# Experts' rows packed into pages that carry over between chunks, with outputs added in device memory

## The edit

Rows of an expert now fill pages of 256 across chunks: a page left open by one chunk is filled on by the next one. Only full pages are computed as a chunk comes in, 128 in all, and at the end 8 last pages, one for each expert, whose empty places GpSimd fills with rows of zero weight: 136 blocks. By the new plan 93 of them run beside graph iterations (3 to 4 in one from iteration 11 on, 8 in each of iterations 28 to 30, 4 in iteration 31) and 43 after the last one. Each scattered row carries 4 more numbers (token, first choice, two for the weight), so that a block knows its tokens and weights. There is no store of `ys`, no gather and no combining: the residual is written to the output, ScalarE weighs the block's output, and GpSimd adds it to the output rows in device memory with two accumulating indirect transfers, after those of the block before have landed. The working out of slots has 64 steps on VectorE for a chunk, before 31.

```diff
-CHUNK_GROUPS = (6, 6, 6, 6, 6, 2)
+CHUNK_GROUPS = (6, 6, 6, 6, 4, 2, 2)
 BS = 256
-SCATTER_GROUPS = 3
-TAIL_BLOCKS = 8
-GATHER_LAG = 6
-RES_AHEAD = 4
+SCATTER_GROUPS = 2
+KEEP = 4
 FREE = 2
+RING = 8
+EXTRA = 4
...
-            nb = ng * GB * P * 2 // BS + NE - 1
-            self.chunks.append((g, ng, n, nb))
-            g, n = g + ng, n + nb
+            g += ng
+            sure.append(2 * g * GB * P // BS - (NE - 1 if g < NG else 0))
         assert g == NG
-        self.blocks = n
-        self.nb_max = max(c[3] for c in self.chunks)
+        self.full = sure[-1]
+        g = 0
+        for c, ng in enumerate(CHUNK_GROUPS):
+            self.chunks.append((g, ng, sure[c], sure[c + 1] - sure[c]))
+            g += ng
+        self.last = len(self.chunks) - 1
+        self.chunks.append((NG, 0, self.full, NE))
+        self.blocks = n = self.full + NE
+
+        self.entries = []
+        for c, (g0, ng, n0, nb) in enumerate(self.chunks[:-1]):
+            self.entries.append((max(n0, 0), min(2 * (g0 + ng) * GB * P // BS, self.full)))
+        self.nb_max = max(max(c[3] for c in self.chunks), max(b - a for a, b in self.entries), self.chunks[-2][3] + NE)
         self.nt_max = max(c[1] for c in self.chunks) * GB
         self.chunk_of = [c for c, (_, _, _, nb) in enumerate(self.chunks) for _ in range(nb)]
         self.chunk_of_group = [c for c, (_, ng, _, _) in enumerate(self.chunks) for _ in range(ng)]
...
             left = ready - n
             later = [a for a in self.avail if a > it]
-            if it > NG:
-                k = min(left, TAIL_BLOCKS)
+            if it >= NG - 1:
+                k = left if it == NG else min(left, KEEP)
             elif later:
...
             def load_rows(n):
+                know(n)
                 if n >= 2:
                     sp.wait_ge(S["bT"], n - 1)
-                sp.dma_start(xb[:, n % 2, :, :], block_rows(xs_dram, n)).then_inc(S[f"rows{n % 2}"], 16)
+                    sp.wait_ge(S["weight"], weights_done(n - 2))
+                sp.dma_start(xb[:, n % 2, :, :].rearrange("p t d -> p (t d)").unsqueeze(1),
+                             xs_dram[bass.ds(known[n][2], 1), :, :].rearrange("a p f -> p a f")).then_inc(S[f"rows{n % 2}"], 16)
...
+            def add_block(n):
+
+
+                c = plan.chunk_of[n]
+                if n == plan.chunks[c][2]:
+                    pool.wait_ge(S["res_out"], 16 * (plan.chunks[c][0] + plan.chunks[c][1]))
+                pool.wait_ge(S["yw"], BT * (n + 1))
+                if n >= 1:
+                    pool.wait_ge(S["added"], 16 * BT * n)
+                for t in range(BT):
+                    pool.indirect_dma_start(out_rows, bass.IndirectOffsetOnAxis(ap=target[:, n % RING, t:t + 1], axis=0),
+                                            yb[:, n % RING, t, :], None, compute_op=ALU.add).then_inc(S["added"], 16)
+
+            def fill_empty(e):
+
+                pool.wait_ge(S["rf"], RF_SLOT)
+                for t in range(2):
+                    pool.indirect_dma_start(xs_rows, bass.IndirectOffsetOnAxis(ap=empty_slot[:, e, t:t + 1], axis=0),
+                                            empty[:, t, :], None, bounds_check=NBLK * BS - 1, oob_is_err=False).then_inc(S["empty"], 16)
...
+                if it <= NG:
+                    for m in plan.at(plan.run, q):
+                        add_block(m)
...
+            def after_groups(it):
+                blocks = plan.at(plan.run, it)
+                for k, m in enumerate(blocks):
+                    if k >= 1:
+                        add_block(m - 1)
+
+                    if SLOTS_AT <= k < SLOTS_AT + 2 * plan.chunks[LAST][1]:
+                        h = k - SLOTS_AT
+                        scatter(plan.chunks[LAST][0] + h // 2, ((0, 1), (2, 3))[h % 2])
+                    elif 0 <= k - SLOTS_AT - 2 * plan.chunks[LAST][1] < NE:
+                        fill_empty(k - SLOTS_AT - 2 * plan.chunks[LAST][1])
+                add_block(plan.blocks - 1)
...
+            def weigh(n):
+                act.wait_ge(S["yb"], n + 1)
+                for t in range(BT):
+                    act.activation(yb[:, n % RING, t, :], yb[:, n % RING, t, :], ACT.Copy,
+                                   scale=row_weight[:, n % RING, t:t + 1]).then_inc(S["yw"], 1)
...
+            def row_targets(m):
+
+                k, c = plan.row_of(m), min(plan.chunk_of[m], LAST)
+                r, w0 = m % RING, weights_done(m - 1)
+                if m < plan.chunks[c][2] + 2:
+                    dve.wait_ge(S["rc"], RC * c + RC_BIAS)
+                if m >= RING:
+                    dve.wait_ge(S["added"], 16 * BT * (m - RING + 1))
+                dve.tensor_scalar(target[:, r, :], xb[:, m % 2, :, D], -1.0, None, ALU.add).then_inc(S["target"], 1)
+                dve.tensor_scalar(first_choice[:, r, :], xb[:, m % 2, :, D + 1], rev_of[:, k:k + 1], -2.0, ALU.is_equal, ALU.mult).then_inc(S["weight"], 1)
+                dve.wait_ge(S["weight"], w0 + 1)
+                dve.scalar_tensor_tensor(out=row_weight[:, r, :], in0=first_choice[:, r, :], scalar=1.0, in1=xb[:, m % 2, :, D + 3],
+                                         op0=ALU.add, op1=ALU.mult).then_inc(S["weight"], 1)
+                dve.wait_ge(S["weight"], w0 + 2)
+                dve.tensor_tensor(row_weight[:, r, :], row_weight[:, r, :], xb[:, m % 2, :, D + 2], ALU.add).then_inc(S["weight"], 1)
+                if may_lack(m):
+                    dve.wait_ge(S["weight"], w0 + 3)
+                    dve.tensor_scalar(row_weight[:, r, :], row_weight[:, r, :], valid[:, k:k + 1], None, ALU.mult).then_inc(S["weight"], 1)
...
             def block_out(n, src):
                 dve.wait_ge(S["bY"], n + 1)
                 dve.wait_ge(S[f"b2_{n % 2}"], 16 * uses(n, 2))
-                if n >= 2:
-                    dve.wait_ge(S[f"ys{n % 2}"], 16 * (n // 2))
-                dve.tensor_tensor(yb[:, n % 2, :, :], src[:, :].rearrange("p (t d) -> p t d", t=BT),
+                if n >= RING:
+                    dve.wait_ge(S["added"], 16 * BT * (n - RING + 1))
+                dve.tensor_tensor(yb[:, n % RING, :, :], src[:, :].rearrange("p (t d) -> p t d", t=BT),
                                   b2_in[:, n % 2, :].unsqueeze(1).broadcast_to([P, BT, D]), ALU.add).then_inc(S["yb"], 1)
...
-            def combine(u):
-                g, b = u // GB, u % GB
-                if b == 0:
-                    dve.wait_ge(S[f"res{g % 4}"], 16 * uses(g, 4))
-                dve.wait_ge(S[f"yg{u % 4}"], 32 * uses(u, 4))
-                dve.scalar_tensor_tensor(out=res[:, g % 4, b, :], in0=yg[:, u % 4, 0, :], scalar=weight[:, 0, u:u + 1],
-                                         in1=res[:, g % 4, b, :], op0=ALU.mult, op1=ALU.add).then_inc(S["part2"], 1)
-                dve.wait_ge(S["part2"], u + 1)
-                dve.scalar_tensor_tensor(out=res[:, g % 4, b, :], in0=yg[:, u % 4, 1, :], scalar=weight[:, 1, u:u + 1],
-                                         in1=res[:, g % 4, b, :], op0=ALU.mult, op1=ALU.add).then_inc(S["sum"], 1)
```

More of the change, by code:

```diff
@@ L50, in __init__ @@
         for c, (g0, ng, _, _) in enumerate(self.chunks):
+            if ng == 0:
+                self.avail.append(self.avail[-1])
+                continue
             last = g0 + ng - 1
             self.route[last + 1] = c
+            if c == self.last:
+                self.avail.append(NG)
+                continue
             it = max(last + 2, free)
@@ L78, in __init__ @@
             n, it = n + k, it + 1
[L81 to L128, removed]
+        self.iterations = NG + 1
+        assert self.it_of[-1] == NG
     def row_of(self, n):
@@ L227, in gnn_moe_kernel @@
     NBLK, NTM, NBM = plan.blocks, plan.nt_max, plan.nb_max
[L228 to L233, removed]
+    DX = D + EXTRA
+    LAST = plan.last
+    TOKENS = NG * GB * P
+    HALF_OPEN = (BS - 1) / 2 / BS
+    ROUND = 12582912.0
+    OUTSIDE = 1048576.0
+    xs_dram = nc.dram_tensor("xs", [NBLK, P, BT * DX], F32, kind="Internal").ap()
+    xs_rows = xs_dram.rearrange("a p (t d) -> (a p t) d", t=BT)
+    out_rows = out.rearrange("b n d -> (b n) d")
     xn2_dram = nc.dram_tensor("xn2d", [NG, P, GB * D], F32, kind="Internal").ap()
@@ L255, in gnn_moe_kernel @@
         rev = sb("rev", [P, NE])
-        chunk_tiles = sorted({c[1] * GB for c in plan.chunks})
+        chunk_tiles = sorted({c[1] * GB for c in plan.chunks[:-1]})
         first_tile = {nt: sb(f"first_tile{nt}", [P, NE, nt]) for nt in chunk_tiles}
-        first_expert = sb("first_expert", [P, NE])
-        slots_no = sb("slots_no", [P, NBM])
+        first_expert = sb("first_expert", [P, 2, NE])
+        expert_no = sb("expert_no", [P, NE])
+        page_no = sb("page_no", [P, plan.full])
+        token_no = sb("token_no", [P, NG * GB])
         ROWS = 2 * NJ + 2 * KC * NE
@@ L394, in scattered, with weights_done, may_lack @@
             return [16 * 2 * GB * len([g for g in range(last) if g % 3 == s]) for s in range(3)]
```

(202 more changed lines are left out.)

266 lines of the change are left out of this document (151 added, 115 removed), and 2 rows, old and new, of the table S.

## What the kernel has to compute

```python
x = x + gnn(layernorm(x), adj, eps, W1, b1, rms_weight, W2, b2)
t = layernorm(x)
rw, re = top_k(softmax(t @ router_w.T), 2); rw = rw / rw.sum(-1)
x = x + t + sum over the two e of rw[e] * (gelu(t @ w1[e] + b1[e]) @ w2[e] + b2[e])
```

## The kernel as it stood

| | us |
|---|---|
| median of 3 runs | 1876.15 (1871.89 to 1876.43) |
| the profiled execution, its own time | 1887.86 |
| span of its trace | 1886.1 |
| PE busy | 1685.9 (89%) |
| DVE busy | 1171.8 (62%) |
| ACT busy | 1100.0 (58%) |
| POOL busy | 626.5 (33%) |

### Its profile

One profiled execution on the slowest core, in us unless ns is written; L12 is line 12 of the kernel. 1 busy time (PEld: TensorE's weight loads), 2 busy tenths in 40 slices (PEclk: granted clock), 3 DMA queues, 4 the chain that ended last, 5 costly groups with the idle time before them and its releaser, 6 DMA issues. The chain is left out here.

```text
span 1886.1 us, 33798 instructions
## 1 busy us (share of the span) xinstructions
PE 1685.9 (89%) x11755; PEld 1544.8 (82%) x11755; DVE 1171.8 (62%) x2599; ACT 1100.0 (58%) x1935; POOL 626.5 (33%) x625
## 2 busy tenths in 40 slices
PE   5999988988999999999999999999899997578871
PEld 4778777877999998998988899988899987578861
DVE  2656556644666756667766676785566775366563
ACT  2576556545776666776666666666576764244430
POOL 0100110461000545021376222246512247474165
PEclk8999999989999999999999999999999998798995
DMA  6264522343444646545666555565645467698895
GB/s 209 79 212 157 179 96 90 137 146 127 163 132 146 208 174 230 171 143 169 234 241 227 169 165 165 190 208 190 231 149 174 138 235 276 232 300 299 304 358 176
DMA packets 189961, 359.70 MB, mean 191 GB/s; under 512 B 20528, under 2 KB 98272, under 8 KB 189664
## 3 DMA queue, kind: packets, MB, share of 16 engines
q1 hardware_dynamic: 164976, 290.37, 45.7%
q0 software_dynamic: 24576, 67.14, 10.2%
q10 hardware_dynamic: 240, 0.03, 0.0%
HBM read 344.88 MB, written 154.14 MB: 265 GB/s over the span
## 5 line engine op out<-in xcount | busy, mean ns | idle before, releaser
L652 POOL DMA_INDIRECT xs<-late,slot x256 | 263.3, 1029 | 174.1 <-DMA late<-xn2d 99.3
L1278 PE MATMUL O<-W_hi,act_hi 128*128 128x256 f32 x1024 | 302.3, 295 | 20.9 <-DVE act_lo L1116 20.9
L684 POOL TENSOR_TENSOR rrms<-ms,neg_half 128x4 f32<-128x4 f32 x32 | 36.4, 1139 | 833.0 <-DVE ms L1075 833.0
L666 POOL DMA_INDIRECT late<-ys,slot x256 | 255.5, 998 | 167.6 <-issue 89.2
L1279 PE MATMUL O<-W_lo,act_hi 128*128 128x256 f32 x1024 | 286.8, 280 | 0.0
L1280 PE MATMUL O<-W_hi,act_lo 128*128 128x256 f32 x1024 | 286.7, 280 | 0.0
L850 ACT ACTIVATE gelu<-F,b_of 128x256 f32<-128x256 f32 x340 | 142.6, 470 | 214.8 <-PE F L1280 197.1
L1116 DVE TENSOR_TENSOR act_lo<-y,act_hi 128x512 fp32r<-128x512 f32 x256 | 176.4, 689 | 147.1 <-ACT act_hi L753 147.0
L1278 PE MATMUL F<-bT_hi,w_in 128*128 128x256 f32 x680 | 215.9, 317 | 26.8 <-DMA w_in<-w1d 25.6
L747 ACT ACTIVATE y<-y,cols 128x512 f32<-128x512 f32 x256 | 183.2, 716 | 91.4 <-DVE y L1111 91.4
L1278 PE MATMUL A<-agg_hi,W_hi 128*128 128x512 f32 x512 | 210.3, 411 | 11.8 <-DVE y L1111 11.6
(11 more groups left out here) (168 smaller groups left out, 3985.1 us busy)
## 6 DMA issues: line engine op xcount, KB each, us to landing
w_in<-w1d SPq DMA_DIRECT2D x170, 512.0 KB
w_in<-w2d SPq DMA_DIRECT2D x170, 512.0 KB
xb<-xs SPq DMA_DIRECT2D x170, 256.0 KB
ys<-late SPq DMA_DIRECT2D x170, 256.0 KB
b_in<-b2d SPq DMA_DIRECT2D x170, 128.0 KB
x_in<-in_x_dram SPq DMA_DIRECT2D x32, 512.0 KB, 7.6
xn2d<-xn SPq DMA_DIRECT2D x32, 512.0 KB, 4.2
x2d<-x SPq DMA_DIRECT2D x32, 512.0 KB, 3.0
```

The costliest lines, as they stand in the source:

```text
L652: pool.indirect_dma_start(xs_dram[c % 2], bass.IndirectOffsetOnAxis(ap=slot[:, c % 3, t, k:k + 1], axis=0), xst[:, g % 3, b, :], None).the ...
L666: pool.indirect_dma_start(yg[:, u % 4, k, :], None, ys_dram[c % 2], bass.IndirectOffsetOnAxis(ap=slot[:, c % 3, (g - g0) * GB + b, k:k + 1 ...
L684: pool.tensor_tensor(rrms[:, :], ms[:, 1, :], neg_half[:, :], ALU.pow).then_inc(S["powr"], 1)
L1278: pe.matmul(dst, hi, m_hi, start=start, stop=False, skip_group_check=True)
```

## Forecast, written ahead of the run

It took TensorE to set the pace beside the graph iterations and serial adds to bound the end: 1485 + 15 (iterations 28 to 30) + 262 (43 blocks) + 10 (last block and landing), about 1770 us, range 1670 to 1890 us.

## On the chip

New time over old: 1.0727, so slower.

The changed kernel takes 2010.92 us (median of 4, 2008.54 to 2022.82) where the kernel before takes 1876.29: 1.0727 times as long, 95% interval 1.0681 to 1.0773. It is slower by 135 us with 34 blocks fewer; the profiled execution spans 2021.0 us.

What follows compares the result with a forecast made beforehand.

Steps and rivals of the forecast that it cites:

- The mechanism: After the last graph iteration: a block's two adds must land before the next block's, so 43 blocks take 262 us.
- serial adds: At the end of the kernel: two issues of 1.9 us plus landing, 6.1 us a block.
- the middle that was taken: Tail blocks: 6.1 us each, the middle of 4.5 to 7.7 us, from gathers landing in 2.6 to 5.8 us.
- The count: After the last graph iteration: 43 blocks to add, plus 10 us for the last block and landing.
- The saving beside the graph iterations: Beside the graph iterations: 23 blocks fewer (116 to 93) save about 75 us, ending near 1485 instead of 1560 us.
- 15 us for iterations 28 to 30: Added because 8 adds (50 us) and scatters stand on GpSimd ahead of the RMS power that TensorE needs.
- The price of a block: Beside the graph iterations: one block costs 3.2 us, taken between at least 2.6 and at most 4.0 us.
- The prediction's floor: Beside the graph iterations: a block costs at least 2.6 us, from 33.8 us alone and 46.5 us with 4.9 blocks.
- The expected gain: Whole kernel: about 1770 us; faster by over 0.3% was given a chance of 0.82.
- The other side: Whole kernel: the slower outcome, near 1910 us by its strongest way; slower was given a chance of 0.15.
- strongest way to slower: Tail: adds land in about 6.8 us, 8.7 us a block, tail 374 us, iterations 28 to 30 25 us more.

## Afterwards

### Why the prediction was wrong

It said 1770 us, faster, and the kernel took 2010.92 us, slower. The main cause is the wait of each block's adds for the adds of the block before. With the adds spread over eight arrays, so that no block waits for the adds of the block before, the kernel took 1820.65 us; the wait costs 190 us, more than the whole 135 us by which the change is slower. The changed kernel's trace shows the same place: behind the last projection of the graph layer (the point from which only blocks are left) GpSimd stands for 218 us waiting for adds to land.

Why the wait stands there, the Trainium skill says on the page "DMA: Bandwidth & Descriptors" (section "Rules for kernel authors"): an accumulating transfer reads its destination and writes it later, what another writes in between is lost, and one should wait for the earlier transfer's semaphore. No run here shows a lost addition; into one array the wait was always kept.

Point by point:

- **The mechanism was right, its price was not.** The prediction named serial adds as what bounds the end, and took 6.1 us a block, from 1.9 us for two issues plus a landing of 2.6 to 5.8 us, both read from the gathers. This is the term that failed. An accumulating transfer took 1.55 us to issue, so two of them with the gap of 0.30 us between them take 3.4 us; the wait that followed was 3 us at the quiet end of the kernel and up to 9.5 us while blocks ran beside it. Together they come to 9.1 us a block on the mean. Part of the error was in the reading: the 5.8 us that stood as the longest landing of a gather is the median, the longest is 7.8 us, so the middle that was taken lay below the usual landing.
- **The count was short too.** Behind the last projection GpSimd still had to add 51 blocks and not 43, and these fill the 467 us from there to the end. The prediction had 285 us for that (1770 less 1485). Of the 8 more, 4 are there by the program's order, which issues the adds of an iteration's blocks in the next one: with eight arrays and no wait there were 47. The other 4 are delay.
- **That the transfers add, and do not only write, counts, and so does the serial order.** With plain writes in place of adds, and the same wait, the kernel took 1876.95 us, 134 us less than the change. With two arrays in turn, each block waiting only for the second before it, it took 1824.86 us (one run). So a shorter link helps, and two chains side by side help more.
- **The saving beside the graph iterations did not come.** The prediction gave 75 us to 23 fewer blocks at 3.2 us each, less 15 us for iterations 28 to 30, which puts the last projection near 1485 us (1545 - 75 + 15); it came at 1554 us, 9 us later than before. Even with no adds at all it came at 1528 us, 17 us earlier than before, so 58 of the 75 us are missing without them. 33 more dependent VectorE steps a chunk, put into the kernel before, moved its last projection from 1545 to 1569 us, 24 us. The change doubles the steps of the routing, and VectorE does them in order between the steps that TensorE waits for. The price of a block was too high as well: in the trace of the kernel before, an iteration took 37.5 us without blocks and 51 us with 5.1 of them, 2.6 us a block, so 23 blocks are worth some 60 us, 15 less. (The prediction's floor was also 2.6 us, but worked from 190 matmuls and 33.8 us an iteration; the trace has 215 and 37.5.) If the two add up, about 20 us are left, and their cause stays open; with no adds, the last three iterations took 194 us and had 324 matmuls (11.6 blocks) more than the three before them, which took 155 us, so a block packed into them cost 3.4 us, more than one saved earlier had brought. The adds delay the last projection by another 25 us (1528 to 1554), 19 of them in the last two iterations, where the adds of 8 blocks and a group's scatters stand on GpSimd ahead of the power for the RMS norm, which GpSimd works out and TensorE needs.
- **The expected gain exists.** With no adds at all the kernel took 1754.97 us (one run), 121 us less than before: that much the pages are worth with the old gathers and sums gone as well and nothing put in their place. The adds then take 66 us for issues and traffic and 190 us for the wait.
- **The other side was named.** The prediction's strongest way to slower had 8.7 us a block and 1910 us. It had the price of a block nearly right, in part by luck: it put 1.9 us for the issues and 6.8 us for the landing, and 3.4 us and 5.7 us (9.1 less 3.4) were measured. It missed the 8 blocks that were queued at the last projection and most of the lost saving before it.

### What to carry to other kernels

Adds into device memory that must be ordered are a chain of round trips: price it as issue plus landing under load (the median landing, not the shortest), times the number of links, and count the links that are still queued when the parallel work ends. Give such a chain a second, disjoint destination before shortening its links; two in flight already brought back nearly all that eight did here (1825 against 1821 us), though the sum of the copies, which was not built or measured, still has to be paid. Work saved on the busiest engine is worth only what the other in-order engines let through: look at what the saving puts on them.

### What the runs showed of the hardware

- An accumulating indirect transfer of 128 rows of 1 KB costs more than a plain one at every step: 1.55 us to issue on GpSimd against 0.96, a shortest landing of 3.5 us against 2.4, and three times the packets. (The median landings, 5.3 us without the wait and 3.0 us with it, were taken under different loads.) On the pages GpSimd's transfers come to 52224 packets with adds and 26112 with plain writes, for the same 71.10 MB: 48 for a plain transfer (544 in all), and 96 more for each of the 272 adds. The bytes read from device memory, as the pages count them, are the same 246.08 MB with adds, with plain writes and without either, so what in the adding takes the time is not shown.
- The Trainium skill's page "DMA: Bandwidth & Descriptors" (section "Anatomy of one DMA — SWDGE (gpsimd) path") fits about 2.0 us plus bytes / 436e3; by that fit 128 KB would take an estimated 2.3 us. Plain writes here come near it at best (2.4 us), adds at best 3.5; the measurement decides.
- TensorE has longer idle times there and is also slower: behind the last projection its granted clock was 0.69 of full with the serial adds, where the stretch is 467 us long, and 0.95 without adds, where it is 225 us (means between the two levels of 1.2 and 2.4 GHz), and about the same number of matmuls (1341 and 1346) was busy for 238 and 176 us. This did not set the end: in the chain of waits from 1640 us on no group of matmuls has more than 0.6%.
